# A two-layer graph network: the last norm's mean folded into the weights, and the last group and products in another order

### What is the reference?

```python
def _layernorm(x, axis=-1, eps=1e-05):
    m = jnp.mean(x, axis=axis, keepdims=True)
    v = jnp.var(x, axis=axis, keepdims=True)
    return (x - m) / jnp.sqrt(v + eps)

# layer 0: e_t = mlp2(edge_attr), x_t = mlp2(x)
msgs = x_t[src] * e_t * dp_scale
aggregated = jax.ops.segment_sum(msgs, dst, num_segments=3125)
out = x + aggregated * res_w
out = (out - mu) * jax.lax.rsqrt(var + EPS) * gamma + beta
x = _layernorm(x + out)

# layer 1: h = x, W is 64 x 128
msum = jax.ops.segment_sum(h[src], dst, num_segments=n)
deg = jax.ops.segment_sum(jnp.ones(src.shape, h.dtype), dst, num_segments=n)
h_N = msum / jnp.maximum(deg, 1.0)[:, None]
h_total = jnp.concatenate([h, h_N], axis=1)
x = _layernorm(x + h_total @ W.T + b)
```

### What does the change do?

The final norm's mean is taken away ahead of time: the mean over the output features is subtracted from each row of the weights (`wab`, residual's identity included) and from the bias, so that what reaches the final norm has a mean of zero. The sum and the centring of each piece are gone. The squares are made on ScalarE block by block with their row sums as an accumulator output (`accum_out`), and the sum of squares on VectorE is gone. The work on the weights moves from ahead of the loop into its fourth group. In the last group `adjacency` stands ahead of `sums`, and VectorE adds their results in that order. Of the last products that fill the time of the last batch, bank 0 stands before the transposes, banks 2 to 6 before the linear and bank 1 behind it.

```diff
--- before.py
+++ after.py
@@ -201,8 +201,8 @@
 
 
         tb = alloc(ctx)
-        fin_sq = tb("fin_sq", [P, 2, FIN, D])
-        fin_stat = tb("fin_stat", [P, 2, 4, FIN])
+        fin_sq = tb("fin_sq", [P, FIN, D])
+        fin_stat = tb("fin_stat", [P, len(PIECES), 3, FIN])
 
 
         ps = ctx.enter_context(nc.psum_tensor("ps", [P, 8, 512], F32))
@@ -290,6 +290,9 @@
         near_used = sem("near_used")
         last_done = sem("last_done")
         last_used = sem("last_used")
+        fin_squared = sem("fin_squared")
+        fin_rooted = sem("fin_rooted")
+        g_summed = sem("g_summed")
         out_ready = sem("out_ready")
         out_written = sem("out_written")
 
@@ -336,6 +339,9 @@
         def near_at(g):
 
             return [c for c, x in enumerate(NEAR) if isinstance(g, int) and x[0] == g]
+
+        def last_of(g):
+            return isinstance(g, int) and g == GROUPS - 1
 
         def exists(g):
             return not isinstance(g, int) or g < GROUPS
@@ -565,6 +571,20 @@
             def deviation(count, st):
                 act.wait_ge(stat_ready, count + 1)
                 nc.scalar.activation(st[:, 2, :], st[:, 1, :], ACT.Sqrt, bias=eps_sb[:, 0:1], scale=1.0 / D).then_inc(root, 1)
+
+            def fin_squares(n, ready, count):
+
+                b0, nb, _ = PIECES[n]
+                act.wait_ge(ready, count)
+                for b in range(nb):
+                    ins = nc.scalar.activation(fin_sq[:, b, :], acc[:, b0 + b, :], ACT.Square, accum_out=fin_stat[:, n, 0, b:b + 1])
+                ins.then_inc(fin_squared, 1)
+
+            def fin_root(n):
+                nb = PIECES[n][1]
+                act.wait_ge(fin_squared, n + 1)
+                nc.scalar.activation(fin_stat[:, n, 1, 0:nb], fin_stat[:, n, 0, 0:nb], ACT.Sqrt, bias=eps_sb[:, 0:1],
+                                     scale=1.0 / D).then_inc(fin_rooted, 1)
 
             def rows_turned(n):
 
@@ -626,12 +646,9 @@
 
                 walk(act, ahead)
                 node_stages(NB - 1)
-                for n, (b0, nb, _) in enumerate(PIECES):
-                    if n:
-                        deviation(2 * NB + n - 1, fin_stat[:, (n - 1) % 2, :, 0:PIECES[n - 1][1]])
-                    square(2 * NB + n, acc[:, b0:b0 + nb, :], fin_sq[:, n % 2, 0:nb, :])
-                n = len(PIECES) - 1
-                deviation(2 * NB + n, fin_stat[:, n % 2, :, 0:PIECES[n][1]])
+                for n, (_, _, upto) in enumerate(PIECES):
+                    fin_squares(n, last_used, upto)
+                    fin_root(n)
             with act.Else():
 
                 act.wait_ge(a_zero, 3)
...
@@ -807,8 +824,12 @@
                     sl, nx = j % SLOTS, (j + 1) % SLOTS
                     if exists(g + 1):
                         edge_rows(g + 1, nx, True)
-                    sums(g, sl)
-                    adjacency(g, j, turn)
+                    if last_of(g):
+                        adjacency(g, j, turn)
+                        sums(g, sl)
+                    else:
+                        sums(g, sl)
+                        adjacency(g, j, turn)
                     if exists(g + 2):
                         hidden(g + 2, (j + 2) % RING, turn + (j + 2) // RING)
 
@@ -831,10 +852,12 @@
                 pe.wait_ge(a_added, GROUPS)
                 pe.wait_ge(near_used, len(NEAR))
                 pe.wait_ge(parts_ready, NB - 1)
-                for f in range(LAST_BANKS):
-                    last_near(f, 0 if f < 2 else LATE, LATE + 1, True, False)
+                last_near(0, 0, LATE + 1, True, False)
                 turned(NB - 1)
+                for f in range(2, LAST_BANKS):
+                    last_near(f, LATE, LATE + 1, True, False)
                 linear(NB - 1)
+                last_near(1, 0, LATE + 1, True, False)
                 pe.wait_ge(parts_ready, NB)
                 for f in range(len(LAST_DSTS)):
                     if f < LAST_BANKS:
@@ -987,16 +1010,26 @@
                                         kf[:, REL, :].rearrange("p (k a) -> p k a", a=1).to_broadcast([P, TILES, SPAN]),
                                         ALU.is_equal).then_inc(oh_done, 1)
 
-            def add_windows(g, sl):
-                base = dve.value_load(base_i[0:1, bass.ds(g, 1)], min_val=0, max_val=N - 1)
+            def add_sums(g, sl, base):
                 dve.wait_ge(s_done, g + 1)
                 wait_from(dve, s_added, g)
                 seg = aggT[:, bass.ds(base, SPAN)]
                 nc.vector.tensor_tensor(seg, ps_s[sl], seg, ALU.add).then_inc(s_added, 1)
+
+            def add_counts(g, base):
                 dve.wait_ge(a_done, g + 1)
                 wait_from(dve, a_added, g)
                 win = A[:, :, bass.ds(base, SPAN)]
                 nc.vector.tensor_tensor(win, ps_a.rearrange("p (b s) -> p b s", s=SPAN), win, ALU.add).then_inc(a_added, 1)
+
+            def add_windows(g, sl):
+                base = dve.value_load(base_i[0:1, bass.ds(g, 1)], min_val=0, max_val=N - 1)
+                if last_of(g):
+                    add_counts(g, base)
+                    add_sums(g, sl, base)
+                else:
+                    add_sums(g, sl, base)
+                    add_counts(g, base)
 
             def g_window_sums(layer, g, sl):
                 dve.wait_ge(g_key_ready[layer], g + 1)
@@ -1095,7 +1128,14 @@
             def weights():
 
                 dve.wait_ge(rest_loaded, REST)
-                nc.vector.tensor_tensor(wab[:, 0, :], wab[:, 0, :], ident[0:D, 0:D], ALU.add).then_inc(root_weights, 1)
+                means = stat[:, 0, 0:3]
+                link(nc.vector.tensor_tensor(wab[:, 0, :], wab[:, 0, :], ident[0:D, 0:D], ALU.add))
+                nc.vector.tensor_reduce(means[:, 2:3], b1_bc[:, :], AX_X, ALU.add)
+                link(nc.vector.tensor_reduce(means[0:D, 0:2], wab, AX_X, ALU.add))
+                link(nc.vector.scalar_tensor_tensor(out=b1_bc[:, :], in0=means[:, 2:3].to_broadcast([P, D]), scalar=-1.0 / D, in1=b1_bc[:, :],
+                                                    op0=ALU.mult, op1=ALU.add))
+                nc.vector.scalar_tensor_tensor(out=wab, in0=means[0:D, 0:2].rearrange("p (h a) -> p h a", a=1).to_broadcast([D, 2, D]),
+                                               scalar=-1.0 / D, in1=wab, op0=ALU.mult, op1=ALU.add).then_inc(root_weights, 1)
                 link(nc.vector.tensor_tensor(scl[:, :], rw_bc[:, 0:1], rw_bc[:, 1:2], ALU.mult))
 
             def node_stages(n):
@@ -1109,8 +1149,8 @@
 
             def mean_added(bank, d0, d1, used):
 
-                m = rows_in(d1 - 1)
                 for d in range(d0, d1):
+                    m = rows_in(d)
                     ins = nc.vector.scalar_tensor_tensor(out=acc[0:m, d, :], in0=ps[0:m, bank, (d - d0) * D:(d - d0 + 1) * D],
                                                          scalar=rdeg[0:m, d:d + 1], in1=acc[0:m, d, :], op0=ALU.mult, op1=ALU.add)
                 ins.then_inc(used, 1)
@@ -1127,23 +1167,14 @@
                 dve.wait_ge(near_used, len(NEAR))
                 mean_added(f % LAST_BANKS, d0, d1, last_used)
 
-            def fin(n):
+            def fin_scale(n):
                 b0, nb, _ = PIECES[n]
-                return acc[:, b0:b0 + nb, :], fin_stat[:, n % 2, :, 0:nb], fin_sq[:, n % 2, 0:nb, :], nb
-
-            def fin_start(n, ready):
-                y, st, sq, nb = fin(n)
-                norm_centre(y, st, norm_sum(y, st, ready), nb)
-
-            def fin_spread(n):
-                y, st, sq, nb = fin(n)
-                norm_spread(2 * NB + n, sq, st)
-
-            def fin_scale(n):
-                y, st, sq, nb = fin(n)
-                norm_scale(2 * NB + n, y, st, nb).then_inc(out_ready, 1)
-
-            weights()
+                y = acc[:, b0:b0 + nb, :]
+                dve.wait_ge(fin_rooted, n + 1)
+                inverse = mark(nc.vector.reciprocal(fin_stat[:, n, 2, 0:nb], fin_stat[:, n, 1, 0:nb]))
+                dve.wait_ge(chain, inverse)
+                nc.vector.tensor_tensor(y, y, col(fin_stat[:, n, 2, 0:nb], nb), ALU.mult).then_inc(out_ready, 1)
+
             fast0 = dve.value_load(flags[0:1, 0:1], min_val=0, max_val=1)
             links_before = links[0]
             with dve.If(fast0 == 1):
@@ -1159,6 +1190,8 @@
                         one_hots(g + 1, (j + 1) % SLOTS)
                     if isinstance(g, int) and g == 0:
                         dve.wait_ge(a_zero, 5)
+                    if isinstance(g, int) and g == RING - 1:
+                        weights()
                     if isinstance(g, int):
                         for c in near_at(g - 1):
                             near_add(c)
@@ -1183,21 +1216,18 @@
                 dve.wait_ge(s_added, GROUPS)
                 node_stages(NB - 1)
                 f = 0
-                for n, (b0, nb, upto) in enumerate(PIECES):
-                    if n:
-                        fin_spread(n - 1)
+                for n, (_, _, upto) in enumerate(PIECES):
```

(19 more changed lines are left out.)

### What does the profiler show before the change?

The page is one execution under the profiler, slowest core; times in us unless marked ns, Lnnn a source line. Parts: engine busy times, 40 slices in busy tenths (PEclk is TensorE's granted clock), DMA queues, the critical chain, the costliest instruction groups (busy, mean ns, idle before and its releaser), DMA issues.

```text
span 1076.4 us, 22722 instructions
## 1 busy us (share of the span) xinstructions
PE 813.7 (76%) x7105; PEld 624.1 (58%) x7105; DVE 601.8 (56%) x1967; ACT 222.6 (21%) x689; POOL 786.6 (73%) x815
## 2 busy tenths in 40 slices
PE   5587686787877878777667877787887888867892
PEld 4465564565655656555555655556675666756772
DVE  6564454565455566545475554565555565555756
ACT  4222112121121122211122112122121121122212
POOL 9777777777777777777777777777777777777730
PEclk8698989979798789999999998989998699999997
DMA  6222222222222222222222222222222222222201
GB/s 163 67 70 66 66 66 66 71 68 66 69 66 64 74 65 70 66 67 66 72 65 69 67 69 66 65 74 65 70 66 71 65 70 66 69 70 70 68 27 33
DMA packets 100394, 73.59 MB, mean 68 GB/s; under 512 B 60549, under 2 KB 86789, under 8 KB 100309
## 3 DMA queue, kind: packets, MB, share of 16 engines
q0 software_dynamic: 25792, 52.87, 17.4%
q1 hardware_dynamic: 70869, 18.27, 7.5%
q10 hardware_dynamic: 3648, 1.34, 0.5%
HBM read 69.97 MB, written 2.44 MB: 67 GB/s over the span
## 4 chain that ended last, share of the span: by engine, by line
PE 41%; DMA 23%; issue 11%; POOL 11%; DVE 8%; ACT 3%; DVEq 1%; POOLq 0%; ACTq 0%; SPq 0%
DMA xg<-xt_table,idx 22%; PE ps L730 15%; POOL xg L467 11%; PE ps L737 9%; PE ps L719 9%; PE ps L707 4%; DVE msg L975 4%; ACT hT L557 3%; PE ps L781 2%; DVE oh_key L985 1%; DMA idx<-src_cols 1%; PE ps L669 1%; PE ps L683 1%; DVE acc L1114 0%; DVE acc L1037 0%
## 5 line engine op out<-in xcount | busy, mean ns | idle before, releaser
L467 POOL DMA_INDIRECT xg<-xt_table,idx x806 | 765.7, 950 | 246.7 <-issue 234.2
L719 PE MATMUL ps<-w2e_bd,hT 128*128 128x128 f32 x1616 | 248.8, 300 | 95.2 <-ACT hT L557 94.8
L719 PEld LDWEIGHTS ps<-w2e_bd,hT 128*128 128x128 f32 x1616 | 208.7, 202 | 133.6 <-ACT hT L557 128.8
L556 ACT ACTIVATE hT<-ps,cols 128x256 f32<-128x256 f32 x202 | 95.6, 473 | 789.5 <-PE ps L707 765.7
L975 DVE TENSOR_TENSOR msg<-ps,xg 128x256 f32<-128x256 f32 x202 | 85.5, 423 | 296.7 <-DMA xg<-xt_table,idx 267.3
L985 DVE TENSOR_SCALAR oh_key<-iota_k,keyf 128x500 bf16<-128x500 f16 x808 | 243.6, 363 | 0.0
L730 PE MATMUL ps<-oh_key,xg 128*128 128x500 bf16 x808 | 236.1, 420 | 0.0
L737 PE MATMUL ps<-oh_rel,msg 128*65 128x20 f32 x1616 | 138.8, 222 | 106.8 <-DVE msg L975 106.4
L737 PEld LDWEIGHTS ps<-oh_rel,msg 128*65 128x65 f32 x1616 | 127.3, 151 | 131.6 <-DVE msg L975 119.9
L999 DVE TENSOR_TENSOR A<-ps,A 128x500 f32 x202 | 137.2, 679 | 100.0 <-PE ps L730 98.5
L707 PEld LDWEIGHTS ps<-ea,w1e_bd 128*128 128x128 f32 x808 | 139.7, 217 | 54.3 <-issue 29.4
(11 more groups left out here) (92 smaller groups left out, 204.7 us busy)
## 6 DMA issues: line engine op xcount, KB each, us to landing
ea<-ea_t SPq DMA_DIRECT2D x202, 64.0 KB
xg<-xt_table,idx POOLq DMA_INDIRECT x806
idx<-src_cols SPq DMA_DIRECT2D x202, 2.0 KB
xt_table<-ident_h ACTq DMA_DIRECT2D x1, 800.0 KB, 8.8
xt_table<-xt_sb SPq DMA_DIRECT2D x6, 128.0 KB, 2.2
out<-acc SPq DMA_DIRECT2D x5, 128.0 KB
xT<-x_t SPq DMA_DIRECT2D x1, 576.0 KB, 4.0
xb<-x_nat SPq DMA_DIRECT2D x4, 128.0 KB
```

What stands on the lines that cost most here:

```text
L467: nc.gpsimd.indirect_dma_start(out=rows[:, j, k, :], out_offset=None, in_=table[:, :], in_offset=bass.IndirectOffsetOnAxis(ap=index[:, j, ...
L556: nc.scalar.activation(hT[:, s, 0, :, :], z, ACT.Relu, bias=b1e_up[:, 0:1], scale=1.0 - SLOPE)
L719: mm = nc.tensor.matmul(ps_e[sl][:, a * P:(a + 1) * P], hT[:, sl, part, a, :], w2e_bd[:, :], start=False, stop=(a == 1 and part == 1))
```

### How fast was the old version?

| what | value |
|---|---|
| median of 3 runs | 1079.82 us (1078.69 to 1080.83) |
| the profiled execution's own time | 1078.24 us |
| its span in the trace | 1076.4 us |
| busy: TensorE, VectorE, ScalarE, GpSimd | 813.7, 601.8, 222.6, 786.6 us |
| TensorE's granted clock over the span | 0.901 |

### What happened to the run time?

Run time went down by 0.97%.

The changed kernel takes 1067.99 us in the median of 4 runs (1066.99 to 1071.44), before 1079.8 us (1078.69 to 1080.83); the ratio is 0.9903 with a 95% interval of 0.989 to 0.9915. That is 11.8 us less. The profiled execution took 1067.24 us.

The account below looks back on a forecast made before the run. Two stretches at the end bounded what the change touches, with ScalarE setting the new tail. Savings of 8.0 us in the tail, 1.8 ahead of it and 0.5 at the start sum to 10.3: 1069.5 us, between 1066.8 and 1072.8.

Parts of the forecast that it names:

- the tail: First add of the last products to the last scale: 20.2 us falls to 12.2, ScalarE setting it, 8.0 less.
- the square with its row sum: In the tail on ScalarE: 25 small squares with row sums at an estimated 0.33 us each, 8.3 us.
- the seven roots: In the tail on ScalarE: roots of 0.30 us with 0.08 for the wait on the squares, 2.7 us.
- VectorE's adds, reciprocals and scales: In the tail: 25 adds of about 0.21 us and seven pairs of reciprocal and scale at 0.55, 9.2 us.
- lower case: In the tail: with squares of 0.24 us, VectorE and ScalarE both need about 10 us, which gives 1067 us.
- The order of the products: Ahead of the tail: 138 products before the transposes, 30 before the linear, 69 behind it; 1.8 us less.
- The last adjacency ahead of its sums: In the last group: the last adjacency is added some 0.4 us sooner, so transposes come at about 1046.8.
- The start: Start of the kernel: the fold's work on the weights leaves it for the fourth group, at most 0.5 us less.
- the middle: Last group's messages to the first add of the last products: 1.8 us less was forecast ahead of the tail.

Follow-up runs that it names:

- run 237: Not a run's label: in the kernel before, TensorE had run 237 products ahead of the transposes, in 8.71 us.

### Why was the prediction right, and which of its terms were off?

**Direction, size and range held.** It forecast 1069.5 us with 1066.8 to 1072.8; 1067.99 us was measured. The main cause is the one it named: in the tail after the edge loop (last adds, final norm, scale) VectorE's work, in turn with ScalarE's, set the pace, and the change took most of it away. The tail shrank from 20.20 to 9.60 us, by 10.60 of the 11.0 us by which the span shrank. Put together from the experiments: with the old arithmetic of the norm (sum, centring and sum of squares on VectorE) in the new, deeper schedule the tail took 16.60 us (3.6 less), with the mean folded into the weights on top of that 10.57 us (6.0 less), with the row sums on ScalarE on top of that 9.60 us (1.0 less). In the other order the shares differ: row sums first 14.51 us (2.1 less), the fold then 9.60 us (4.9 less). In the kernel's time the row sums on top of the fold don't show: 1067.08 us without them, 1067.99 with them. VectorE was busy for 16.10 of the tail's 20.20 us before, for 15.88 of 16.60 with the schedule alone, for 10.33 of 10.57 with the fold too.

**The schedule was not priced by itself.** In the new schedule a piece is scaled two pieces later than its adds. The prediction built the new tail from busy times and so counted the hidden round trips with the rest. In the trace of before VectorE waited about 0.5 us in each piece of 3.0 us for the square of the piece that it had just centred. Taking up a piece's square and root later, behind the adds and sums of the next pieces, fills that wait: VectorE's idle time in the tail fell from 4.1 to 0.7 us with the same work, and the tail by 3.6 us.

**Mis-sized term: the square with its row sum.** The prediction let ScalarE set the tail, and the chain of waits runs through it. But it took 0.33 us for each square, from a 128x64 cast of 0.24 us and a margin for the row sum, so 8.3 us for 25. In the trace a square takes 0.24 us and the read of the accumulator 0.19 us, but they overlap: the next square starts 0.24 us after the one before (1055.76, 1056.00). In the chain of waits the squares take 6.1 us in all, and the seven roots with the gaps around them 2.3 us where 2.7 was taken. ScalarE needed 8.4 us from its first square to the end of its last root, not 11.0. That makes the tail 9.6 us instead of the forecast 12.2. VectorE's adds, reciprocals and scales, taken as 9.2 us, were busy for 8.52. The prediction's lower case, squares of 0.24 us with about 10 us on both engines and 1067 us in all, is what came. The Trainium skill (ScalarE: Activation LUTs, What ACT_TABLE_LOAD costs) gives 186 ns + 0.833 ns per element for an ACTIVATE with immediate scale and bias and an overlap of about 93 ns between two in a row. The estimate from this page for 64 elements is 239 ns, and the trace's median of 25 is 239 ns. The overlap in this trace is of that size: the read behind a square starts 0.09 us before the square ends (1055.91, 1056.00).

**The order of the products came as forecast, but what it hides was not named.** Before, TensorE had run 237 products while the node rows waited, and the last products could start only 1.3 us after the linear had ended, with TensorE idle in between. With 138 products ahead of the transposes, 30 ahead of the linear and 69 behind it, the stretch from the last messages to the first add went from 14.99 to 13.29 us, 1.7 where 1.8 was forecast. With the order alone put back it was 15.14 us, and the tail stayed at 9.60 us. Part of what the old order paid is TensorE's clock, which stood at 0.50 (1.2 GHz) under its 237 products for a while, before and in the kernel with the order put back, and under the 138 of the changed kernel as well:

```profile
1041.30:1043.00 1.70, 1.63 (x32) 1.66 (x33) 1.21 (x6) 0.35 (x2) 0.00 (x0) 0.50 0.00 0
1045.00:1047.00 2.00, 2.00 (x73) 2.00 (x70) 1.19 (x5) 0.60 (x2) 0.00 (x0) 1.00 0.04 12
```

```profile
1042.00:1044.00 2.00, 2.00 (x42) 2.00 (x40) 1.32 (x6) 0.45 (x2) 0.00 (x0) 0.50 0.01 4
```

The first two windows are from before, the last from the changed kernel. With the fold alone undone 138 products took 4.18 us at full clock; at that rate 237 would take 7.2 us instead of 8.71, so an estimated 1.5 us of the 14.99 is this clock. The new order gave 13.29 us with it and 13.39 without (fold undone), as the 138 products end before the node rows are ready either way. No run has the old order at full clock.

**The last adjacency ahead of its sums gave less than forecast: 0.15 us, not 0.4.** The adjacency now gets added 1.38 us after the start of the last messages instead of 2.10, but the sums follow it on TensorE, and the last batch's first operation starts 2.67 us after them instead of 2.82. The last to finish is what counts, and that is now the sums.

**The start gave 0.08 us, where the sum counted 0.5.** The work on the weights was to leave the start of the kernel. Without it VectorE's memset of its part of A starts 2.75 us after the instruction that makes the branch's flag, against 2.83 before; the gap in front of it, in which the trace shows no wait, grew from 2.21 to 2.59 us. The four kernels of the experiments show 2.75 or 2.76. By the second group's messages 0.02 us is left (47.18 against 47.20).

**What the errors did together.** The tail was 2.6 us better than forecast. The start (0.4), the middle (0.1) and the stores (0.25 longer behind the last scale) took back 0.8 us of that. The edge loop ended 1.05 us later in the profiled execution, behind a low clock of TensorE at the start (below). The kernel with only the row sums undone runs the same edge loop, had the full clock there and ended it at 1038.19, so the change doesn't force the loss. Without it the other stretches give an estimated 12.05 us less, 1067.8 us, which lies inside the range too.

**Not settled.** What relieving ScalarE next would bring to the tail. Both engines are within 1.5 us of its length, and the chain of waits runs through ScalarE without a gap, so less work on VectorE alone should not shorten it. Taking 3.8 us of work from ScalarE at the price of 1.8 us on VectorE made it 1.0 us longer; no run relieves ScalarE alone.

### What carries over to other kernels?

When a stretch alternates between two engines, write down the work of each in it and the wait in one period: the wait goes with a deeper schedule (here 3.6 us), the rest went only with work that was taken away (here 7.0 us), until the chain of waits ran through the other engine. A mean over the features in front of a norm that follows a linear layer can be taken out of the weights once, and is then gone from every row. Before moving work to a less busy engine as many small instructions, measure the distance between their starts, not their durations.

### What did the runs show of the hardware?

**The edge loop ends one to three microseconds later when TensorE's clock is low at its start.** But for the work on the weights, the loop up to the last group is the same in all six kernels. Its last messages started at 1039.43 in the changed kernel, 1040.27 with the order undone and 1041.14 with the fold undone; and at 1037.74 with the old arithmetic, 1038.19 with the row sums undone and 1038.38 before. The granted clock between 48 and 52 us divides them: 0.50 (1.2 GHz) in the three late ones, 1.00 (2.4 GHz) in the three early ones. Before and after:

```profile
48.00:52.00 4.00, 3.10 (x25) 2.42 (x25) 2.31 (x8) 1.10 (x5) 3.02 (x4) 1.00 0.24 66
```

```profile
48.00:52.00 4.00, 3.78 (x19) 3.12 (x20) 1.11 (x5) 0.26 (x2) 3.00 (x4) 0.50 0.25 66
```

At half clock the second group's adjacency products end later, and GpSimd's gather for the sixth group, which writes into the buffer that they read, has to wait for them. The products and the gather, before and after:

```profile
49.69 1.01 PE L730 MATMUL ps<-oh_key,xg 128*128 128x500 bf16 x4
...
52.23 0.95 POOL L467 DMA_INDIRECT xg<-xt_table,idx  x1 [0.30 <-issue]
```

```profile
50.94 1.50 PE L747 MATMUL ps<-oh_key,xg 128*128 128x500 bf16 x4
...
53.22 0.94 POOL L473 DMA_INDIRECT xg<-xt_table,idx  x1 [1.31 <-issue]
```

In the changed kernel the gather starts 0.78 us after the products' end (52.44), as the fifth group's does behind the first group's products (46.44 and 47.22); before, they had ended at 50.70, and the gather didn't wait. GpSimd issues a gather every 1.25 us behind that (54.46, 55.71 after), and the loop ends 1.05 us later. With the fold undone the clock stayed at 0.50 up to 56 us, and the seventh group's gather waited 1.3 us as well. With the order undone and with the row sums undone the code of the loop is that of the changed kernel, and one shows 0.50, the other 1.00: what decides it stays open. Differences of 1 us between kernels of this kind are read from stretches of the trace, not from medians.

**TensorE's clock falls for a while near the end of the loop in five of the six traces, and where it falls decides what it costs.** Before, in the changed kernel, with the row sums undone and with the order undone it falls right behind the last group (to 0.50 in 1041.3 to 1043.0, 1042.0 to 1044.0, 1041.0 to 1044.0 and 1043.0 to 1046.0 us; in the changed kernel TensorE had been idle for 0.96 and 0.51 us shortly before): in the new order that is under the 138 products, which have time, in the old one under the 237, which everything else waits for. With the old arithmetic in the new schedule it stayed at 1.00 there and fell, to 0.50 from 1048.4 to 1050.4 us, behind the 1.96 us in which TensorE waited for the node rows, onto the linear and the last products: that stretch took 1.4 us longer than with the fold undone. There TensorE was idle for the same 1.96 us, and the clock stayed at 1.00:

```profile
1047.70:1049.70 2.00, 0.04 (x2) 0.01 (x1) 1.13 (x5) 0.60 (x2) 0.00 (x0) 1.00 0.01 4
1049.70:1051.50 1.80, 1.80 (x36) 1.66 (x36) 0.00 (x0) 0.37 (x1) 0.00 (x0) 1.00 0.00 0
```

The Trainium skill (TensorE: Matmul & The Clock Gate, What's actually happening) says that the throttled state is the default and that activity releases it; by that rule a gap can bring it back, and of these two traces one agrees. What decided between the two runs stays open.
